# Routing and last gather by groups of four blocks, with signatures in the first scatter

**Profile.** The page is one execution under the profiler, slowest core; times in us unless marked ns, Lnnn a source line. Parts: engine busy times, 40 slices in busy tenths (PEclk is TensorE's granted clock), DMA queues, the critical chain, the costliest instruction groups (busy, mean ns, idle before and its releaser), DMA issues. The chain is left out here.

```text
span 4330.7 us, 63921 instructions
## 1 busy us (share of the span) xinstructions
PE 2933.7 (68%) x18116; PEld 2329.6 (54%) x18116; DVE 2416.8 (56%) x7364; ACT 1930.0 (45%) x6944; POOL 1649.5 (38%) x2724
## 2 busy tenths in 40 slices
PE   5868888888888888988888853097999221332310
PEld 2347777776777777777777743095666110222210
DVE  0036565656656565656565645054666651999871
ACT  0025354544444444445354521055666102988850
POOL 0023323333333333333333211402564026777766
PEclk9967777878777777777777765598999555555555
DMA  9600000000000000000000001322111212222214
GB/s 359 183 24 5 9 5 9 6 9 8 6 8 7 8 6 8 6 8 6 9 5 9 4 25 48 111 63 61 45 53 40 81 50 85 69 68 70 72 55 115
DMA packets 220282, 196.81 MB, mean 45 GB/s; under 512 B 20114, under 2 KB 209208, under 8 KB 215416
## 3 DMA queue, kind: packets, MB, share of 16 engines
q1 hardware_dynamic: 193640, 151.55, 11.8%
q10 hardware_dynamic: 17344, 23.63, 1.6%
q0 software_dynamic: 9088, 18.63, 1.4%
HBM read 130.73 MB, written 65.54 MB: 45 GB/s over the span
## 5 line engine op out<-in xcount | busy, mean ns | idle before, releaser
L697 PE MATMUL l_ps<-l_c_ident,l_P 114*71 114x114 f32 x2560 | 421.6, 329 | 122.8 <-DVE l_P L464 101.1
L383 POOL TENSOR_SCALAR l_rstd<-l_mv 71x2 f32<-71x2 f32 x192 | 38.4, 200 | 1122.9 <-DVE l_mv L441 1117.8
L697 PEld LDWEIGHTS l_ps<-l_c_ident,l_P 114*71 114x71 f32 x2560 | 359.4, 186 | 184.8 <-DVE l_P L464 127.5
L1488 ACT ACTIVATE f_pieces<-f_hn,f_shift,f_slope 128x128 f32<-128x128 f32 x1088 | 429.0, 487 | 0.0
L1460 POOL TENSOR_SCALAR f_pieces<-f_hn,f_slope,f_shift 128x128 f32<-128x128 f32 x850 | 376.6, 459 | 0.0
L470 ACT ACTIVATE l_PT<-l_ps 71x342 f32<-71x342 f32 (+1 forms) x512 | 178.5, 404 | 371.1 <-PE l_ps L697 370.0
L455 DVE TENSOR_REDUCE l_nb<-l_ps 114x3 f32<-114x426 f32 (+1 forms) x512 | 239.7, 518 | 108.6 <-PE l_ps L690 94.9
L631 ACT ACTIVATE l_P<-l_ps,l_nb,l_rq 114x142 f32<-114x142 f32 x640 | 288.9, 478 | 13.5 <-DVE l_nb L544 13.5
L686 PE MATMUL l_ps<-l_kT,l_q 64*114 64x142 f32 x1280 | 287.6, 394 | 10.5 <-DVE l_PT L470 10.5
L470 DVE COPY l_PT<-l_ps 71x342 f32<-71x342 f32 (+1 forms) x512 | 202.4, 444 | 162.6 <-PE l_ps L697 158.9
L1540 PE MATMUL f_y_ps<-f_w,f_hs 128*128 128x128 f32 x272 | 69.6, 437 | 326.8 <-DVEq L1644 326.8
(11 more groups left out here) (264 smaller groups left out, 7488.2 us busy)
## 6 DMA issues: line engine op xcount, KB each, us to landing
pt_x<-in_x SPq DMA_DIRECT2D x24, 1568.0 KB
f_w<-in_f_w SPq DMA_DIRECT2D x136, 144.5 KB
sorted<-pt_zeros ACTq DMA_DIRECT2D x13, 1024.0 KB, 41.2
f_x<-sorted SPq DMA_DIRECT2D x34, 256.0 KB
y<-f_y SPq DMA_DIRECT2D x34, 256.0 KB
f_x<-sorted SPq DMA_DIRECT2D x80, 64.0 KB
y<-f_y SPq DMA_DIRECT2D x80, 64.0 KB, 1.5
f_w_all<-in_f_w SPq DMA_DIRECT2D x8, 578.0 KB
```

Of the source, the lines that this page charges most:

```text
L697: ins = tr(ps[l][:TH, bank, CR * i:CR * i + CR], P[:, l, c0 + i, TH * khalf:TH * khalf + TH], ident[:CR, :CR])
L1488: return a_(dst, src, ACT.Identity, scale=a, bias=b)
```

**Timings so far.**

| what | us |
|---|---|
| median of 3 runs (range) | 4339.47 (4331.85 to 4339.9) |
| the profiled execution's own time | 4332.75 |
| its span | 4330.7 |
| first routing: scores and ranks | 120.2 (2556.8 to 2677.0) |
| first routing: bases | 6.0 (2677.0 to 2683.0) |
| first routing: scatter and end of stage | 104.0 (2683.0 to 2787.0) |
| second routing: load and signatures | 25.9 (3381.0 to 3406.9) |
| second routing: scores and ranks | 119.1 (3406.9 to 3526.0) |
| second routing: bases | 14.0 (3526.0 to 3540.0) |
| second routing: scatter and end of stage | 104.0 (3540.0 to 3644.0) |
| last gather | 120.7 (4210.0 to 4330.7) |

**Task.**

```python
def _L0_ffn_ref(...):
    ...
    probs = jax.nn.softmax(t @ gate_W + gate_b, axis=-1)
    idx = jnp.argmax(probs, axis=-1)
    gw = jnp.max(probs, axis=-1)
    hid = jax.nn.gelu(jnp.einsum('nd,edf->enf', t, W1) + b1[:, None, :])
    out_all = jnp.einsum('enf,efd->end', hid, W2) + b2[:, None, :]
    onehot = jax.nn.one_hot(idx, E, dtype=t.dtype)
    out = jnp.einsum('ne,end->nd', onehot, out_all)
    out = out * gw[:, None]
...
def _L1_ffn_ref(...):
    ...
    tile_sigs = jnp.sign(Wd.mean(axis=1))
    cluster_sigs = jnp.sign(tile_sigs.reshape(C, TPC, D).mean(1))
    in_sigs = jnp.sign(xf)
    best_c = jnp.argmax(in_sigs @ cluster_sigs.T, axis=-1)
    tile_scores = (in_sigs @ tile_sigs.T).reshape(N, C, TPC)
    sc = jnp.take_along_axis(tile_scores, best_c[:, None, None], axis=1)[:, 0, :]
    local_best = jnp.argmax(sc, axis=-1)
    tidx = best_c * TPC + local_best
    ...
    y = jnp.einsum('nh,ndh->nd', hs, Wu[tidx]) * scale[tidx][:, None]
    return x + y.reshape(B, S, D)
```

**Modification.** Both routings go by groups of four blocks. TensorE's program runs the transposes of group g, the scores of group g-1 and the ranks of group g-2 in one iteration, in separate PSUM tiles; the ranks of a group are one triangular matmul, three matmuls of ones that add each block's one-hot rows to the blocks behind it, and one with the carry. Vector operations cover a whole group, except the addition of the cluster bonus. GpSimd sums a group's one-hot rows (pairs, four, carry). Copies of one-hot rows and results fall away. Bases and slots are computed by chunks of eight blocks, each released to the scatter on its own; the scatter takes its offsets from `slots` without a copy, with three row buffers instead of two. The signatures are computed in the first routing: their load is issued behind the first row chunks, their vector work stands behind the slots. The gather works by groups of four in six buffers of four blocks, loads the whole residual at once, and stores by groups. The loops are written out. Below is the core of the diff; the lines that it replaces are in the listing above.

```diff
+def route(net, tag, ne, nb, source, score_consts, score_stage, preload):
...
+    GB = 4
+    NG = -(-NT // GB)
+    NC = -(-NT // SC)
...
+            load(0)
...
+            for g in range(1, NG):
+                load(g)
...
+            for c in range(3):
+                load_chunk(c)
+            preload.get("sync", lambda e: None)(sp)
...
+            def transposes(g):
+                pe.wait_ge(x_loaded[g % XR], 16 * (g // XR) + 16)
+                done(pe, "xT", g - 1)
+                for b in range(blocks(g)):
+                    ins = tr(ps_t[g % 2][:, 128 * b:128 * b + 128], x[:, g % XR, b], ident[:])
+                ins.then_inc(s("x_transposed"), 1)
+            def ranks(g):
+                q, n = g % 2, blocks(g)
+                done(pe, "onehot", g + 1)
+                done(pe, "acc", g + 1)
+                done(pe, "weighted", g - 1)
+                out = ps_r[q][:, :n * ne].rearrange("p (b e) -> p b e", b=n)
+                oh = onehot[:, GB * g:GB * g + n]
+                mm(out, upper[:], oh, start=True, stop=False)
+                for b in range(n - 1):
+                    mm(out[:, b + 1:], ones[:], onehot[:, GB * g + b].unsqueeze(1).broadcast_to([128, n - 1 - b, ne]), start=False, stop=False)
+                mm(out, ones[:], acc[:, q].unsqueeze(1).broadcast_to([128, n, ne]), start=False, stop=True).then_inc(s("rank_done"), 1)
+            for g in range(NG + 2):
+                if g < NG:
+                    transposes(g)
+                if 1 <= g <= NG:
+                    score["pe"](pe, g - 1)
+                if g >= 2:
+                    ranks(g - 2)
...
+            def keep_rank(g):
+                q, n = g % 2, blocks(g)
+                done(dve, "rank_done", g + 1)
+                v_.tensor_tensor(weighted[:, q, :n], ps_r[q][:, :n * ne].rearrange("p (b e) -> p b e", b=n), onehot[:, GB * g:GB * g + n], ALU.mult).then_inc(s("weighted"), 1)
+                done(dve, "weighted", g + 1)
+                v_.tensor_reduce(rank[:, GB * g:GB * g + n], weighted[:, q, :n], AX.X, ALU.add).then_inc(s("rank"), 1)
+            for g in range(NG + 2):
+                if g < NG:
+                    score["dve"](dve, g)
+                if g >= 2:
+                    keep_rank(g - 2)
...
+            for c in range(NC):
+                a, n = SC * c, chunk(c)
+                v_.tensor_tensor(base_of[:, a:a + n], onehot[:, a:a + n], ends[:, ne:].unsqueeze(1).broadcast_to([128, n, ne]), ALU.mult).then_inc(s("base_of"), 1)
+                dve.wait_ge(s("base_of"), c + 1)
+                v_.tensor_reduce(slot_f[:, a:a + n], base_of[:, a:a + n], AX.X, ALU.add).then_inc(s("base_sum"), 1)
+                dve.wait_ge(s("base_sum"), c + 1)
+                dve.wait_ge(s("rank"), min(NG, -(-(a + n) // GB)))
+                v_.tensor_tensor(slots[:, a:a + n], slot_f[:, a:a + n], rank[:, a:a + n], ALU.add).then_inc(s("slots"), 1)
...
+            score.get("dve_end", lambda e: None)(dve)
+            preload.get("dve", lambda e: None)(dve)
...
+            gp.memset(acc[:, 0], 0.0).then_inc(s("acc"), 1)
+            pool.wait_ge(s("onehot_set"), 1)
+            for g in range(NG):
+                q = g % 2
+                done(pool, "onehot", g + 1)
+                gp.tensor_tensor(pair[:, q], onehot[:, GB * g:GB * g + 2], onehot[:, GB * g + 2:GB * g + 4], ALU.add).then_inc(s("pair"), 1)
+                done(pool, "pair", g + 1)
+                gp.tensor_tensor(four[:, q], pair[:, q, 0], pair[:, q, 1], ALU.add).then_inc(s("four"), 1)
+                done(pool, "four", g + 1)
+                done(pool, "acc", g + 1)
+                done(pool, "rank_done", g)
+                gp.tensor_tensor(acc[:, (g + 1) % 2], acc[:, q], four[:, q], ALU.add).then_inc(s("acc"), 1)
+            for c in range(NC):
+                pool.wait_ge(s("slots"), c + 1)
+                pool.wait_ge(x_again[c % 3], 16 * (c // 3) + 16)
                 pool.sem_inc(s("settled"), 1)
+                for b in range(chunk(c)):
+                    j = SC * c + b
+                    gp.indirect_dma_start(io[f"sorted{tag[-1]}"], bass.IndirectOffsetOnAxis(slots[:, j:j + 1], 0),
+                                          x_chunk[:, c % 3, b], None).then_inc(scattered[c % 3], 16)
...
+def gate_scores(env):
...
+    def dve(eng, g):
+        v_, q, n = nc.vector, g % 2, blocks(g)
+        order = consts["order"][:].unsqueeze(1).broadcast_to([128, n, E0])
+        done(eng, "scores_done", g + 1)
+        done(eng, "ex", g - 1)
+        v_.tensor_tensor(lg[:, q, :n], ps_s[q][:, :E0 * n].rearrange("p (b e) -> p b e", b=n), consts["gb"][:].unsqueeze(1).broadcast_to([128, n, E0]), ALU.add).then_inc(s("lg"), 1)
+        done(eng, "lg", g + 1)
+        v_.tensor_reduce(mx[:, q, :n], lg[:, q, :n], AX.X, ALU.max).then_inc(s("mx"), 1)
+        done(eng, "mx", g + 1)
+        v_.tensor_tensor(lg[:, q, :n], lg[:, q, :n], mx[:, q, :n].unsqueeze(2).broadcast_to([128, n, E0]), ALU.subtract).then_inc(s("lg0"), 1)
+        done(eng, "lg0", g + 1)
+        v_.scalar_tensor_tensor(first[:, q, :n], lg[:, q, :n], 0.0, order, ALU.is_equal, ALU.mult).then_inc(s("first"), 1)
+        done(eng, "first", g + 1)
+        v_.tensor_reduce(mx2[:, q, :n], first[:, q, :n], AX.X, ALU.max).then_inc(s("mx2"), 1)
+        done(eng, "mx2", g + 1)
+        v_.tensor_tensor(onehot[:, GB * g:GB * g + n], first[:, q, :n], mx2[:, q, :n].unsqueeze(2).broadcast_to([128, n, E0]), ALU.is_equal).then_inc(s("onehot"), 1)
+        if g:
+            sums(eng, g - 1)
...
+def sign_scores(env):
...
+    def dve(eng, g):
+        v_, q, n = nc.vector, g % 2, blocks(g)
+        done(eng, "scores_done", g + 1)
+        v_.tensor_tensor(key[:, q, :n], ps_s[q][:, :W * n].rearrange("p (b e) -> p b e", b=n), consts["order"][:].unsqueeze(1).broadcast_to([128, n, W]), ALU.add).then_inc(s("key"), 1)
+        done(eng, "key", g + 1)
+        v_.tensor_reduce(mx[:, q, :n, 0], key[:, q, :n, :CL], AX.X, ALU.max).then_inc(s("mx_c"), 1)
+        done(eng, "mx_c", g + 1)
+        v_.tensor_tensor(big[:, q, :n], key[:, q, :n, :CL], mx[:, q, :n, 0].unsqueeze(2).broadcast_to([128, n, CL]), ALU.is_equal).then_inc(s("big"), 1)
+        done(eng, "big", g + 1)
+        for b in range(n):
+            kt = key[:, q, b, CL:].rearrange("p (c t) -> p c t", c=CL)
+            ins = v_.scalar_tensor_tensor(kt, big[:, q, b].unsqueeze(2).broadcast_to([128, CL, T1 // CL]), float(1 << 15), kt, ALU.mult, ALU.add)
+        ins.then_inc(s("key_t"), 1)
+        done(eng, "key_t", g + 1)
+        v_.tensor_reduce(mx[:, q, :n, 1], key[:, q, :n, CL:], AX.X, ALU.max).then_inc(s("mx_t"), 1)
+        done(eng, "mx_t", g + 1)
+        v_.tensor_tensor(onehot[:, GB * g:GB * g + n], key[:, q, :n, CL:], mx[:, q, :n, 1].unsqueeze(2).broadcast_to([128, n, T1]), ALU.is_equal).then_inc(s("onehot"), 1)
...
+def signatures(net, ctx):
...
+        eng.dma_start(wd[:], io["wdT"]).then_inc(s("wd_loaded"), 16)
...
+def route_experts(net):
+    with ExitStack() as ctx:
+        preload = signatures(net, ctx)
+        route(net, "r0", E0, NB0, net.io["t"].rearrange("b t d -> (b t) d"), ("gw", "gb", "order"), gate_scores, preload)
...
+    route(net, "r1", T1, NB1, net.io["xf"].rearrange("b t d -> (b t) d"), ("order",), sign_scores, {})
...
@@ gather_out
+        GB, R = 4, 6
...
+            for g in range(NG):
+                sp.dma_start(r3[:, GB * g:GB * g + blocks(g)], r3_rows[:, GB * g:GB * g + blocks(g)]).then_inc(s(f"r3_loaded_{g}"), 16)
...
+            for g in range(NG):
+                if g >= R:
+                    pool.wait_ge(s("sum"), g - R + 1)
+                pool.sem_inc(s("settled"), 1)
+                for b in range(blocks(g)):
+                    j = GB * g + b
+                    nc.gpsimd.indirect_dma_start(y[:, g % R, b], None, io["y1"], bass.IndirectOffsetOnAxis(slots[:, j:j + 1], 0)).then_inc(gathered[g % R], 16)
 
         @block.vector
         def _(dve):
+            for g in range(NG):
+                k, n = g % R, blocks(g)
+                dve.wait_ge(gathered[k], 16 * GB * (g // R) + 16 * n)
+                dve.wait_ge(s(f"r3_loaded_{g}"), 16)
+                if g >= R:
+                    dve.wait_ge(stored[k], 16 * (g // R))
+                nc.vector.tensor_tensor(out[:, k, :n], y[:, k, :n], r3[:, GB * g:GB * g + n], ALU.add).then_inc(s("sum"), 1)
...
+            for g in range(NG):
+                k, n = g % R, blocks(g)
+                act.wait_ge(s("sum"), g + 1)
+                act.dma_start(out_rows[:, GB * g:GB * g + n], out[:, k, :n]).then_inc(stored[k], 16)
```

More of the change, by code:

```diff
@@ L868, in route @@
         ident = consts["ident"]
[L869 to L876, removed]
+        XR = 6
+        x = sb("x", [128, XR, GB, D])
+        onehot = sb("onehot", [128, NG * GB, ne], BF16)
+        pair = sb("pair", [128, 2, 2, ne], BF16)
+        four = sb("four", [128, 2, ne], BF16)
+        acc = sb("acc", [128, 2, ne], BF16)
+        weighted = sb("weighted", [128, 2, GB, ne])
```

(206 more changed lines are left out.)

130 lines of the change are left out of this document (7 added, 123 removed).

**Effect.** Run time went down by 4.4%.

The changed kernel takes 4158.34 us (median of 4 runs, 4138.41 to 4166.2) against 4339.68 us before: ratio 0.9564, 95% interval 0.9534 to 0.9594. The profiled execution took 4166.2 us.

What follows compares the result with a forecast made beforehand. Routing and last gather lie between barriers, so cuts in their longest chain leave the total: -53, -52, -20, -10, -3, -12 and -23 sum to -173, taking 4339.5 to 4166 us, 4130 to 4198 in 8 of 10 cases.

Steps and rivals of the forecast that it cites:

- The steps of one group follow each other: First routing: transposes, scores, one-hot rows and ranks run in sequence, a group of four blocks starting every 6.54 us.
- each rank waits for the block-by-block carry: First routing: ranks wait for the carry the vector engine adds per block; overlap, GpSimd carry and joined blocks bring -53 us.
- TensorE paces the first loop, the vector engine the second: Routing loops: TensorE should set the first's pace, the vector engine the second's; 67 us each, for 120 and 119.
- A group takes 3.5 us in both loops: Both routings: 3.5 us per group of four blocks, about 67 us per loop; -53 us first, -52 us second.
- The mis-sized term of the first loop: First routing, TensorE's work per group: transposes 1.09, scores 1.85, ranks about 0.5, together 3.5 us.
- The 0.5 us for the ranks: First routing: about 0.5 us of TensorE time per group for five rank matmuls.
- The size of a wide instruction: Second routing: five vector operations per group cover about 256 elements, 0.45 us each by the 71x284 row.
- Signatures behind the first scatter: Signatures: 10.7 us of load wait, 8.7 us of reduction and small steps move behind the first scatter, -20 us.
- bases by chunks: Bases: chunks replace 4.9 + 4.9 us by about 1 before the first scatter, -10 us, and -3 in first routing.
- Scatters and gather: Issue-bound, 1.26 x 71 = 89.5 us; no index copies, -12 us; gather without buffer waits, 121 to about 98, -23.
- The way to end slower: Loops stay at 120 us, transfers stretch to 1.6 us (+70), signature load delays scatter 12 us: about 4353 us; slower: 0.03.
- Stages that are not touched: Patch tokens, layer 0, experts, layer 1 and splines: forecast difference 0 us.

**Why the prediction was right, and where it was off.**

The forecast was 4166 us, 173 us below; measured are 4158 us, 181 below, and 196.5 us in the changed stages of the profiles. The main cause is the overlap of three groups in the two routing loops: with the overlap undone alone, they took 93.9 and 98.4 us against 49.0 and 59.3 with it and 120.2 and 118.8 before, and the kernel 4234.63 us. With wide vector instructions and the carry on GpSimd undone as well, they took 114.5 and 115.0 us, and 71.2 and 92.3 with the overlap alone put back; so the overlap is worth 66 to 84 us, by the order in which it is added. The other 66 us, in the starts of the routings, the bases, the scatters and the gather, are read from the stages of the two profiles; no run undid them one by one.

- The steps of one group follow each other, each rank waits for the block-by-block carry, and overlap lets one engine set the pace: right on the overlap. With one group at a time TensorE stood 0.69 us for the copy of the transposed rows and 1.41 us for the one-hot rows in each group, and a group took 5.22 us; overlapped, TensorE is busy for 20.00 of 20 us and a group takes 2.59 us. The waits for the carry were real, 0.45 us for each of three blocks of a group (1.35 of 6.54 us), but what they cost by themselves is not shown: a kernel without them, with ranks by groups, but one group at a time, vector instructions of one block and the carry on the vector engine, still took 114.5 us for the first loop, as TensorE stood 2.58 us a group for the one-hot rows and not 1.78.
- TensorE paces the first loop, the vector engine the second: right. With the three additions of the carry put back on the vector engine, the first loop grew by 1 us and the second by 10.
- A group takes 3.5 us in both loops: this is the step that missed. The mis-sized term of the first loop is TensorE's work: 1.09 + 1.85 + 0.5 us forecast, 0.89 + 1.56 + 0.14 us measured. The durations of the rows before run from the first start to the last end, and the end of one matmul lies under the beginning of the next. The Trainium skill states this in "TensorE: Matmul & The Clock Gate", section "Step-by-step: what each phase is for": the drain of one matmul overlaps the fill of the next. The trace agrees: the next transposes start 0.03 us after the start of a rank matmul that is listed with 0.19 us. The rows of before could have told: by the starts the transposes took 0.92 us there (2563.41 to 2564.33), not 1.09. At the scores this explains 0.16 of 0.29 us, as they are listed with 1.72 us here; why they are not listed with 1.85 again is open. The 0.5 us for the ranks came from no row; the five rank matmuls, with at most 32 columns, take 0.14 us. The loop thus gained 71 us, not 53.
- In the second loop the vector engine needs 3.18 us a group, not 3.5. By their starts the five wide instructions take 2.07 us, not 2.25, and the small ones with the four additions 1.11, not 1.25. Part of this is that an instruction can start before the one ahead has ended (the multiplication of the ranks, 3370.92 us, starts 0.07 us before the one-hot instruction, 0.42 us from 3370.57, is over). The loop gained 59.5 us, not 52. The size of a wide instruction was right: 0.45 us forecast for about 256 elements, 0.42 us measured. The Trainium skill, "VectorE: DVE Perf Modes", section "The TRN2 errata — SBUF-src ops pay a fixed extra latency per instruction", has a fixed cost per instruction, and its formula for a fp32 addition of two tensors, (N+151)/0.96, gives as an estimate 191 ns for 32 and 424 ns for 256 elements. The trace agrees: instructions on two tensors took 191 ns for 32 elements and 425 ns for 256.
- Signatures behind the first scatter bring 20 us, bases by chunks 13: right, -22 with the starts of both routings and -12.5. The 8.6 us reduction runs beside the scatter. The 4 MB load was issued at 2611.56 us, behind the loop's last row loads, and landed 16.9 us later; TensorE waited 0.4 us for rows in the whole loop, at its start.
- Scatters and gather are bound by the issue of 71 transfers each, 1.26 us a transfer, and gain 12 and 23 us without pauses: right, -9.7 and -21.6. Transfers took 0.97 to 0.98 us and 0.30 us of issue.
- The way to end slower (handoffs hold the loops at 120 us, transfers stretch to 1.6 us, the load delays the scatter): none of the three happened. The loops took 49.0 and 59.3 us, a transfer 1.27 to 1.28 us with its issue, and the scatters waited 2.1 us in all for their rows.
- Stages that are not touched keep their time, as the sum had nothing for them: their code stayed, but patch tokens and layer 0 took 2575 us in the changed kernel's profile and 2550 in that of before, and 2548 to 2600 in five other kernels with the same code. That is why 196 us in the stages show as 166 us between the two profiled spans, and why the total came out close although the loops gained 26 us more than forecast: that two misses nearly cancelled is luck.

**What to carry to other kernels.**

Where the busiest engine of a loop stands idle for a good part of the time (here the vector engine, 31% of the first loop and 18% of the second) and its waits end at another engine's step of the same iteration, reorder the engines' programs so that each works on another iteration; then ask which engine is full, and only then shorten that engine's instructions or move them away. Work moved off an engine that does not set the pace brings next to nothing: forming the carry, the running sum of the one-hot rows, on GpSimd was worth 1 us in the first loop and 10 us in the second. Size TensorE's part by the starts of successive groups, not by the sum of listed durations.

**What the runs showed of the hardware.**

- Patch tokens and layer 0, with the same code in seven kernels, took 2548 to 2600 us, with a mean granted clock between 400 and 2500 us of 0.75 to 0.77: a spread of 51 us, more than what both loops together lost with vector instructions of one block (37 us) or with the carry on the vector engine (11 us). What moves the clock there was not tried.
- In the first loop of the changed kernel TensorE was busy for 46.75 of 49 us, and for 20.00 of 20 us in the middle, and the granted clock stayed at 0.50, the lower level (1.2 GHz).
- A vector instruction of 8 elements took 0.16 us, of 32 elements 0.19 us, of 256 elements 0.42 us; joining four blocks of 8 therefore costs little more than one. What it saves is less than three instructions, as four of 8 elements in a row overlap: such a row of reductions took 0.35 us in all.
